# First layer of a four-part transformer kernel: the attention mask added through a spare row of keys and queries instead of by mask products

## The chip, the cores and the metric

One core of one Trainium2 chip. The metric is the device time of one launch in microseconds (us), the median of several runs. The kernel's program is written out engine by engine: TensorE (PE, with its weight loads as PEld), VectorE (DVE), ScalarE (ACT), GpSimd (POOL) and SyncE (SP, which only issues DMAs), tied by semaphores.

## The reference, cut to what matters

```python
# x: (64, 128, 256), context: (64, 128, 192), context_mask: (64, 128) of bool
def _L0_xattn_ref(x, context, context_mask, Wq, Wk, Wv, Wo):      # 16 heads of 16
    q = (x @ Wq).reshape(B, N, HEADS, hd).transpose(0, 2, 1, 3)
    k = (context @ Wk).reshape(B, M, HEADS, hd).transpose(0, 2, 1, 3)
    v = (context @ Wv).reshape(B, M, HEADS, hd).transpose(0, 2, 1, 3)
    scores = jnp.einsum('bhid,bhjd->bhij', q, k) * scale
    scores = jnp.where(context_mask[:, None, None, :], scores, max_neg)
    attn = jax.nn.softmax(scores, axis=-1)
    out = jnp.einsum('bhij,bhjd->bhid', attn, v)
    return out.transpose(0, 2, 1, 3).reshape(B, N, DIM) @ Wo

x = x + _L0_xattn_ref(_layernorm(x, axis=-1), ctx_768, mask_BxS2_bf1, ...)
x = x + _L0_ffn_ref(_layernorm(x, axis=-1), ...)     # 8 experts, a router with a capacity
x = x + _L1_xattn_ref(_layernorm(x, axis=-1), ctx_768, ...)
x = x + _L1_ffn_ref(_layernorm(x, axis=-1), ...)
```

## The kernel before

The program has three phases: the first layer's attention with the router (`phase_first_layer`), the experts, and the second layer. Only the first phase is touched.

It runs 32 jobs of two batch rows. The 16 heads lie in two halves u of 128 rows. In a half, each strip r of 32 rows holds two heads: an even one in rows 0 to 15 of the strip and an odd one in rows 16 to 31. The keys of a job are therefore written twice by DVE (`K^`, L518 and L519): `kE` with the odd heads' rows zeroed and `kO` with the even heads' rows zeroed, so that a product over the whole strip against the common queries `qT` (`Q^`, L515, scaled by 0.25) gives one head's scores.

One score round (`S0` for the first batch row of a job, `S1` for the second) fills four PSUM tiles, one for each strip r, of four heads x 128 keys. It begins with four mask products (L657): a row of ones against the mask row, 512 columns of bf16, which put 0 or minus 2^127 in the tile. Then come 16 products of queries and keys (L666), added on top. The mask row is made by DVE (`mk`, L508) for four jobs at a time, 1024 columns, from the mask's bytes.

After a round, DVE takes the row maxima (`x`, L501), ACT the exponentials and sums (`e`, L445), DVE the reciprocal (`i`, L504), POOL multiplies (`n`, L394), PE turns the result (`T`, L676; T1.0, T0.0 and so on: batch row, then first or second pair of strips), ACT copies it out (L451), and PE multiplies it with the values (`A`, L687) and with Wo (`O`, L643). Beside it runs the layer norm of a later job: DVE's statistics (`st`, L472 and L478), POOL's `rs` (L373, L375) and `nm` (L380), PE's turn `Tx` (L629) and DVE's copy. A second norm (`st1`, `rs1`, `nm1`, `Tn`) feeds the router (`L`, `r.sh`, `r.oh`, `r.n`), which works every fourth job, and POOL's `put` sends rows out by indirect DMA (L421).

The order on each engine is a table written by hand (`FIRST_PE_ORDER` and so on), repeated once an iteration; `name:s` stands for the piece of job k - s in iteration k. Of DVE's table the end matters here: `... S0.x0 S0.x1 S0.x3 V^ L^ r.sh mk:-1 st:-1 S0.x2 Tn^`, and then the next turn's `r.oh S0.i0 K^`. POOL's is `rs nm rs1 S0.n0 nm1` and then seven `n` and `put`. Product tiles go round four PSUM banks: a product waits until what stood in its bank four fills earlier has been copied out (`free_bank`).

Iterations are told apart by k here. Every fourth one (k = 3, 7, ..., 27) has `mk`, from 7 on together with `r.sh` and followed by `r.oh`; these are called router iterations.

Of the kernel before, what the change touches and what calls it, by code (L numbers as in the profile page):

```python
# [36 lines left out]
def consts_array():  # L37

    i = np.arange(P)
    parts = [np.eye(P), i[:, None] <= i[None, :], np.ones((P, P)),  # L40
             (i % 32 < 16)[:, None], (i % 32 >= 16)[:, None],
             np.broadcast_to(np.arange(8), (P, 8)), np.full((P, 2), -0.5),
             np.full((P, 2), 1e-5), np.full((P, 2), 1e-6)]
# [121 lines left out]
def phase_first_layer(nc, io, scratch, keep, cst, consts_in, cell, w1_first):  # L165
# [67 lines left out]
    with ExitStack() as es:  # L233
        def sb(name, shape, dt=F32):
            return es.enter_context(nc.sbuf_tensor("a_" + name, [P] + shape, dt))
# [363 lines left out]
        def _(pe):  # L599
# [1047 lines left out]
```

## Time and profile before

| | |
|---|---|
| median of 3 runs | 4100.9 us (4100.56 to 4101.86) |
| the profiled execution | 4101.14 us, with a span of 4099.0 us |
| busy over the span | PE 98%, DVE 58%, ACT 64%, POOL 47% |
| first layer | to about 640 us of the span |
| S0's mask round of job 0, of job 31 | starts at 21.23 us, at 597.51 us |

A row of a timeline gives the start in us from the span's start, the length in us, the engine, line and operation, what is written and read, the number of instructions merged, and in brackets the idle time of the engine ahead of it with what ended it. PE time is modelled for matmuls in a pipeline, so a busy PE is not PE at its peak. The granted clock of TensorE is 1.00 at 2.4 GHz and 0.50 at 1.2 GHz.

### The profile page before, as it was taken

What the parts mean: (1) busy time and instruction counts of PE and PEld (TensorE: products, weight loads), DVE (VectorE), ACT (ScalarE), POOL (GpSimd) and SP (SyncE); (2) the same over time, 40 slices, a digit from 0 to 9 for tenths busy, and PEclk for the clock granted to TensorE, in tenths of its full rate; (3) what the DMA queues carried; (4) which work ended last, traced back from release to release, by engine and by line L of the source; (5) the groups of instructions that cost most, each with busy time, mean ns of one, the idle gap of its engine ahead of it and who ended that gap; (6) DMA issues with size and microseconds to landing.
All of it is one profiled execution on the core that took longest, in us unless ns stands there. A gap on an engine that the chain in (4) does not pass through costs nothing.

```text
span 4099.0 us, 100758 instructions
## 1 busy us (share of the span) xinstructions
PE 4001.1 (98%) x38276; PEld 3406.3 (83%) x38276; DVE 2391.6 (58%) x6184; ACT 2622.6 (64%) x11786; POOL 1930.3 (47%) x2011
## 2 busy tenths in 40 slices
PE   8999998999999999999999999999999999999997
PEld 6888886668888888888888888888888888888886
DVE  5777772016556566666666666666665565666553
ACT  6888881115666666666666666666666666666664
POOL 5888883013444444444444444444444444444443
PEclk9999999999999999999999999999999999999999
DMA  3232214421000000000000000000000000000000
GB/s 104 70 96 72 65 53 135 155 95 40 14 12 14 17 14 14 13 14 14 15 15 13 14 13 13 15 18 12 13 12 12 12 12 12 12 12 12 7 4 9
DMA packets 117866, 129.73 MB, mean 32 GB/s; under 512 B 12006, under 2 KB 110676, under 8 KB 117264
## 3 DMA queue, kind: packets, MB, share of 16 engines
q1 hardware_dynamic: 105648, 109.80, 8.4%
q0 software_dynamic: 6144, 8.43, 0.7%
q8 instruction: 311, 5.10, 0.5%
q10 hardware_dynamic: 5600, 5.07, 0.4%
q14 instruction: 163, 1.34, 0.1%
HBM read 89.68 MB, written 41.94 MB: 32 GB/s over the span
## 4 chain that ended last, share of the span: by engine, by line
PE 76%; DVE 1%; ACT 0%; issue 0%; POOL 0%; POOLq 0%; ACTq 0%
PE c_product L1422 37%; PE c_product L1433 15%; PE c_product L1481 10%; PE c_scores L1471 7%; PE c_product L1504 5%; PE c_product L1492 2%; DVE c_qT L1277 1%; PE c_product L1410 1%; ACT c_probs L1234 0%; PE c_product L1541 0%; ACT c_front_probs L1234 0%; DVE c_nodes L1277 0%; DVE c_neg_max L1286 0%; POOL c_probs L1188 0%; DVE c_nodes L1348 0%
## 5 line engine op out<-in xcount | busy, mean ns | idle before, releaser
L1188 POOL TENSOR_TENSOR c_probs<-c_probs,c_row_inv 128x512 f32<-128x512 f32 x768 | 794.9, 1043 | 1390.4 <-DVE c_row_inv L1289 1384.4
L1234 ACT ACTIVATE c_probs<-c_scores,c_neg_max 128x128 f32<-128x128 f32 x3072 | 1084.3, 407 | 354.1 <-DVE c_neg_max L1286 354.0
L1422 PE MATMUL c_product<-c_nodes,cell_w 128*128 128x256 f32 x4352 | 1067.0, 383 | 4.9 <-DVE c_nodes L1277 3.1
L1422 PEld LDWEIGHTS c_product<-c_nodes,cell_w 128*128 128x128 f32 x4352 | 795.8, 190 | 125.1 <-DVE c_nodes L1277 11.9
L1234 ACT ACTIVATION_READ_ACCUMULATOR c_probs<-c_scores,c_neg_max 128x1 f32 x3072 | 758.5, 247 | 0.0
L1286 DVE TENSOR_REDUCE c_neg_max<-c_scores 128x4 f32<-128x512 f32 x1024 | 658.2, 679 | 169.5 <-PE c_scores L1471 161.7
L1240 ACT COPY c_probsT<-c_product 128x512 f32<-128x512 f32 x768 | 419.8, 600 | 462.2 <-PE c_product L1481 458.2
L1234 ACT ACTIVATE c_front_probs<-c_scores,c_neg_max 128x128 f32<-128x128 f32 x1024 | 364.7, 394 | 170.2 <-DVE c_neg_max L1286 170.2
L1433 PE MATMUL c_product<-cell_w,c_nodes 128*128 128x256 f32 x1792 | 430.1, 380 | 0.0
L445 ACT ACTIVATE a_probs<-a_scores,a_neg_max 128x128 f32<-128x128 f32 x1024 | 361.2, 399 | 84.0 <-DVE a_neg_max L501 83.3
L1481 PE MATMUL c_product<-consts_sb,c_probs 128*128 128x128 f32 x3072 | 404.0, 275 | 5.4 <-POOL c_probs L1188 5.4
L1481 PEld LDWEIGHTS c_product<-consts_sb,c_probs 128*128 128x128 f32 x3072 | 355.3, 141 | 46.9 <-POOL c_probs L1188 7.3
L1188 POOL TENSOR_TENSOR c_front_probs<-c_front_probs,c_row_inv 128x512 f32<-128x512 f32 x256 | 270.0, 1056 | 258.5 <-DVE c_row_inv L1289 256.9
L1433 PEld LDWEIGHTS c_product<-cell_w,c_nodes 128*128 128x128 f32 x1792 | 328.8, 190 | 39.1 <-issue 0.6
L1289 DVE RECIPROCAL c_row_inv<-c_row_sum 128x4 f32<-128x4 f32 x1024 | 167.9, 169 | 329.3 <-ACT c_probs L1234 225.4
L1422 PE MATMUL c_product<-c_oT,cell_w 128*128 128x256 f32 x1280 | 329.2, 380 | 0.0
L394 POOL TENSOR_TENSOR a_probs<-a_probs,a_row_inv 128x512 f32<-128x512 f32 x256 | 258.8, 1041 | 28.6 <-DVE a_row_inv L504 28.6
L1422 PEld LDWEIGHTS c_product<-c_oT,cell_w 128*128 128x128 f32 x1280 | 242.6, 190 | 35.1 <-DVE c_oT L1277 2.4
L1277 DVE TENSOR_SCALAR c_oT<-c_product,cell_b 128x256 f32<-128x256 f32 x384 | 167.9, 479 | 140.1 <-PE c_product L1504 139.2
L1277 DVE TENSOR_SCALAR c_qT<-c_product,cell_b 128x256 f32<-128x256 f32 x384 | 166.3, 474 | 136.4 <-PE c_product L1422 134.8
L445 ACT ACTIVATION_READ_ACCUMULATOR a_probs<-a_scores,a_neg_max 128x1 f32 x1024 | 244.9, 239 | 0.0
L1234 ACT ACTIVATION_READ_ACCUMULATOR c_front_probs<-c_scores,c_neg_max 128x1 f32 x1024 | 238.7, 233 | 0.0
(167 smaller groups left out, 6501.6 us busy)
## 6 DMA issues: line engine op xcount, KB each, us to landing
e_w<-in_L_ffn_w SPq DMA_DIRECT2D x12, 1024.0 KB, 6.1
a_x<-in_x SPq DMA_DIRECT2D x32, 256.0 KB, 2.9
a_ctxT<-in_ctx_pairsT SPq DMA_DIRECT2D x32, 256.0 KB, 3.1
x<-a_x SPq DMA_DIRECT2D x32, 256.0 KB, 2.1
xn<-a_xn SPq DMA_DIRECT2D x32, 256.0 KB, 2.2
c_routed<-xn SPq DMA_DIRECT2D x32, 256.0 KB, 2.7
c_x<-x SPq DMA_DIRECT2D x32, 256.0 KB, 3.1
c_ctxT<-in_ctx_pairsT SPq DMA_DIRECT2D x32, 256.0 KB, 2.8
```

The costliest lines, as they stand in the source:

```text
L394: nc.gpsimd.tensor_tensor(p, p, rinv[:, j % 2, b, r].unsqueeze(2).broadcast_to([P, 4, T]), ALU.mult).then_inc(norm_made, 1)
L445: a = nc.scalar.activation(pr[:, j % 2, b, r, k], S[r][:, k], ACT.Exp, bias=nmax[:, j % 2, b, r, k:k + 1], accum_out=rsum[:, j % 2, b, r, ...
L1188: nc.gpsimd.tensor_tensor(e, e, rinv[:, i, r].unsqueeze(2).broadcast_to([P, 4, T]), ALU.mult).then_inc(norm_made, 1)
L1234: a = nc.scalar.activation(probs(n)[:, r, k], S[r][:, k], ACT.Exp, bias=nmax[:, i, r, k:k + 1], accum_out=rsum[:, i, r, k:k + 1])
L1240: nc.scalar.copy(probsT(n)[:, int(n[-1])], bank(n, j)[:]).then_inc(pT_made, 1)
L1277: k = V.tensor_scalar(dst[:, u], m[:, u], bias[:, u:u + 1], scalar, ALU.add, *([then] if then else []))
L1286: V.tensor_reduce(nmax[:, i, r], S[r][:], AX.X, ALU.max, negate=True).then_inc(max_made, 1)
L1422: i = T_.matmul(m[:, u], w[:, k, u * P:(u + 1) * P], src[:, k], start=n == 0, stop=n == last)
L1433: i = T_.matmul(m[:, b], src[:, k, b * T:(b + 1) * T], w[:, k], start=n == 0, stop=n == len(steps) - 1)
L1471: i = T_.matmul(S[r][:, k], q[e, u, b * T:(b + 1) * T], w[e, u, b * T:(b + 1) * T], start=True, stop=True)
L1481: i = T_.transpose(m[:, k], probs(name)[:, r, k], ident)
L1504: i = T_.matmul(m[32 * r:32 * r + 32, u, b * T:(b + 1) * T], va[:, group(c), b, h:h + 32], pT[:, group(c), r, k], start=True, stop=True)
```

## The change

The score products carry the mask. In the strips of `kE`, rows 16 to 31 were zero; now row 16 holds the mask row (0, or minus 2^127 where a key is masked), and a separate copy of the queries, `qE`, holds 1 in that row. For `kO` and `qO` the row is 0. `Q^` thus writes the queries twice, with two scalar columns each, and `K^` multiplies and adds the mask row in one instruction (scalar_tensor_tensor). The four mask products are gone from each round, and the wait for the exponentials of the round before stands at the first of the score products. `mk` now writes two row sets of 512 columns, for two jobs at a time (`MASK_JOBS` 2 in place of 4), each with two scalar columns; its DMAs are half as large and twice as many.

```diff
+    for row in (16, 0):
+        spare = (i % 32 == row)[:, None]
+        parts += [spare * NEG, ~spare * 0.25, spare]
...
-    MASK_JOBS, SENDS, RING = 4, 3, 3
+    MASK_JOBS, SENDS, RING = 2, 3, 3
...
-                    V.tensor_scalar(mkb[:, g % 2], mku[:, g % 2], 1.0, NEG, ALU.subtract, ALU.mult).then_inc(mask_made, 1)
+                    for h in range(2):
+                        spare = cst[:, C_SPARE + 3 * h:C_SPARE + 3 * h + 1]
+                        k = V.tensor_scalar(mkr[:, g % 2, h], mku[:, g % 2], spare, spare, ALU.mult, ALU.subtract)
+                    k.then_inc(mask_made, 1)
...
-                    V.tensor_scalar(qT[:, o], product(n, j), 0.25, None, ALU.mult).then_inc(prod_used, 1)
+                    m = product(n, j)
+                    for h, q in enumerate((qE, qO)):
+                        c = C_SPARE + 3 * h + 1
+                        k = V.tensor_scalar(q[:, o], m, cst[:, c:c + 1], cst[:, c + 1:c + 2], ALU.mult, ALU.add)
+                    k.then_inc(prod_used, 1)
...
-                    V.tensor_scalar(kE[:, o], m, cst[:, C_EVEN:C_EVEN + 1], None, ALU.mult)
-                    V.tensor_scalar(kO[:, o], m, cst[:, C_ODD:C_ODD + 1], None, ALU.mult).then_inc(prod_used, 1)
+                    dve.wait_ge(mask_made, j // MASK_JOBS + 1)
+                    t0 = j % MASK_JOBS * W2
+                    for h, (a, c) in enumerate(((kE, C_EVEN), (kO, C_ODD))):
+                        k = V.scalar_tensor_tensor(out=a[:, o], in0=m, scalar=cst[:, c:c + 1], op0=ALU.mult, op1=ALU.add,
+                                                   in1=mkr[:, j // MASK_JOBS % 2, h, t0:t0 + W2].unsqueeze(1).broadcast_to([P, 2, W2]))
+                    k.then_inc(prod_used, 1)
...
-                    pe.wait_ge(mask_made, j // MASK_JOBS + 1)
-                    for r in range(ROWS):
-                        if (n, j) in round_before:
-                            n0, j0 = round_before[n, j]
-                            pe.wait_ge(exp_made, n_exp[f"{n0}.e{r}", j0])
-                        g = slice(32 * r, 32 * r + 32)
-                        off = (PAIR * (j % MASK_JOBS) + b) * T
-                        T_.matmul(S[r][:], one_row[g],
-                                  mkb[g, j // MASK_JOBS % 2, off:off + T].unsqueeze(1).broadcast_to([32, 4, T]),
-                                  start=True, stop=False)
                     landed("Q", j)
                     landed("K", j)
                     for k in range(4):
-                        u, w = k // 2, (kE, kO)[k % 2]
+                        u, q, w = k // 2, (qE, qO)[k % 2], (kE, kO)[k % 2]
                         for r in range(ROWS):
+                            if k == 0 and (n, j) in round_before:
+                                n0, j0 = round_before[n, j]
+                                pe.wait_ge(exp_made, n_exp[f"{n0}.e{r}", j0])
                             g = slice(32 * r, 32 * r + 32)
-                            i = T_.matmul(S[r][:, k], qT[g, o, u, b * T:(b + 1) * T], w[g, o, u, b * T:(b + 1) * T],
-                                          start=False, stop=k == 3)
+                            i = T_.matmul(S[r][:, k], q[g, o, u, b * T:(b + 1) * T], w[g, o, u, b * T:(b + 1) * T],
+                                          start=True, stop=True)
```

On PE, in iteration 9, before: the turns `T`, then round `S0` of job 9 with its four mask products, then the values of the same job (`a_wv`).

```order
L676 MATMUL a_product<-consts_sb,a_probs 128x128 x16
L657 MATMUL a_scores<-a_mask_add,a_one_row 128x512 x4
L666 MATMUL a_scores<-a_kT_even,a_qT 128x128 x4
L666 MATMUL a_scores<-a_kT_odd,a_qT 128x128 x4
L666 MATMUL a_scores<-a_kT_even,a_qT 128x128 x4
L666 MATMUL a_scores<-a_kT_odd,a_qT 128x128 x4
L643 MATMUL a_product<-a_wv,a_ctxT 128x256 x4
```

And the same place now, with the lines of the changed program.

```order
L676 MATMUL a_product<-consts_sb,a_probs 128x128 x16
L666 MATMUL a_scores<-a_kT_even,a_qT_even 128x128 x4
L666 MATMUL a_scores<-a_kT_odd,a_qT_odd 128x128 x4
L666 MATMUL a_scores<-a_kT_even,a_qT_even 128x128 x4
L666 MATMUL a_scores<-a_kT_odd,a_qT_odd 128x128 x4
L650 MATMUL a_product<-a_wv,a_ctxT 128x256 x4
```

The first score products now stand right behind the turns; the 16 products keep their number and order.

On DVE, at the end of the table in iteration 9, before: the maxima of `S0`, the values (`V^`), the router's logits (`L^`), then the statistics `st` of a later job and what follows.

```order
L501 TENSOR_REDUCE a_neg_max<-a_scores 128x4 x3
L523 COPY a_v_even_odd<-a_product 128x8x2x16 x2
L549 TENSOR_TENSOR a_logits<-a_product,a_b_switch 128x16
L472 BN_STATS a_stats<-a_x 128x6 x2
L478 BN_AGGR a_mean_var<-a_stats 128x2 x2
L501 TENSOR_REDUCE a_neg_max<-a_scores 128x4
L535 COPY a_xn1T<-a_product 128x512
```

And now, in the changed program.

```order
L498 TENSOR_REDUCE a_neg_max<-a_scores 128x4 x3
L531 COPY a_v_even_odd<-a_product 128x8x2x16 x2
L557 TENSOR_TENSOR a_logits<-a_product,a_b_switch 128x16
L507 TENSOR_SCALAR a_mask_rows<-a_mask_u,consts_sb 128x512 x2
L474 BN_STATS a_stats<-a_x 128x6 x2
L480 BN_AGGR a_mean_var<-a_stats 128x2 x2
L498 TENSOR_REDUCE a_neg_max<-a_scores 128x4
L543 COPY a_xn1T<-a_product 128x512
```

The pair of mask instructions has come in ahead of `st`, in an iteration that had no `mk`: with two jobs to a group it stands in k = 1, 5, 9, ..., 29 too, as well as in k = 3, 7, ..., 27 as before.

## Rows read from the trace of the kernel before

**Rows 1.** Window, S0 to S0: length; PE, PEld, DVE, ACT, POOL busy; clock, DMA.
```profile
279.28:297.07 17.79, 17.57 (x217) 15.17 (x216) 13.37 (x37) 15.47 (x73) 16.70 (x19) 1.00 0.26 73
```

**Rows 2.** Timeline of PE in the iteration from 279.28 us.
```profile
295.61 1.53 PE L676 MATMUL a_product<-consts_sb,a_probs 128*128 128x128 f32 x12 [0.22 <-POOL a_probs L394]
297.07 0.39 PE L657 MATMUL a_scores<-a_mask_add,a_one_row 32*128 32x512 bf16 x4
297.30 0.39 PE L666 MATMUL a_scores<-a_kT_even,a_qT 32*128 32x128 f32 x8
```

**Rows 3.** Timeline of POOL in the same iteration.
```profile
284.59 0.19 POOL L373 TENSOR_TENSOR a_var_eps<-a_mean_var,consts_sb 128x2 f32<-128x2 f32 x1 [0.28 <-DVE a_mean_var L478]
285.76 2.43 POOL L380 TENSOR_SCALAR a_xn<-a_x,a_mean_var,a_rstd 128x256 f32<-128x256 f32 x2 [0.18 <-POOL a_rstd L375]
...
292.52 7.02 POOL L394 TENSOR_TENSOR a_probs<-a_probs,a_row_inv 128x512 f32<-128x512 f32 x7
```

**Rows 4.** Timeline of DVE in the same iteration.
```profile
280.60 1.89 DVE L501 TENSOR_REDUCE a_neg_max<-a_scores 128x4 f32<-128x512 f32 x3 [0.99 <-PE a_scores L666]
283.48 0.74 DVE L472 BATCH_NORM_STATS2 a_stats<-a_x 128x6 f32<-128x256 f32 x2
...
286.42 0.75 DVE L518 TENSOR_SCALAR a_kT_even<-a_product,consts_sb 128x512 f32<-128x512 f32 x1 [0.65 <-PE a_product L636]
...
288.82 0.69 DVE L501 TENSOR_REDUCE a_neg_max<-a_scores 128x4 f32<-128x512 f32 x1 [0.91 <-PE a_scores L666]
...
295.00 0.69 DVE L528 TENSOR_TENSOR a_x<-a_product,a_x 128x512 f32<-128x512 f32 x1 [0.94 <-PE a_product L643]
```

**Rows 5.** Timelines of PEld and DVE: S0 of jobs 2 to 4, and iteration 3's `mk`.
```profile
58.65 0.10 PEld L657 LDWEIGHTS a_scores<-a_mask_add,a_one_row 32*128 32x128 bf16 x4 [0.17 <-issue]
76.15 0.10 PEld L657 LDWEIGHTS a_scores<-a_mask_add,a_one_row 32*128 32x128 bf16 x4 [0.17 <-issue]
80.08 0.68 DVE L508 TENSOR_SCALAR a_mask_add<-a_mask_u 128x1024 bf16<-128x1024 uint8 x1
80.67 0.74 DVE L472 BATCH_NORM_STATS2 a_stats<-a_x 128x6 f32<-128x256 f32 x2
94.25 0.10 PEld L657 LDWEIGHTS a_scores<-a_mask_add,a_one_row 32*128 32x128 bf16 x4 [0.17 <-issue]
```

**Rows 6.** The same place in a router iteration, with POOL's `put`.
```profile
301.12 0.99 POOL L421 DMA_INDIRECT buf<-a_xn,slots  x1 [0.30 <-issue]
301.79 0.83 DVE L508 TENSOR_SCALAR a_mask_add<-a_mask_u 128x1024 bf16<-128x1024 uint8 x1
```

**Rows 7.** DVE by line, tile and shape: busy us, mean ns of one, idle before.
```profile
L1313 DVE TENSOR_SCALAR c_front_kT_even<-c_product,c_bk,consts_sb 128x256 f32<-128x256 f32 x64 | 34.4, 538 | 5.8 <-PE c_product L1422 5.8
L518 DVE TENSOR_SCALAR a_kT_even<-a_product,consts_sb 128x512 f32<-128x512 f32 x32 | 23.8, 743 | 14.2 <-PE a_product L636 14.2
L515 DVE TENSOR_SCALAR a_qT<-a_product 128x512 f32<-128x512 f32 x32 | 22.0, 688 | 17.9 <-PE a_product L636 17.9
```

**Rows 8.** DVE by line: ns min/median/max, first and last start.
```profile
L1271 DVE TENSOR_SCALAR c_xn<-c_x,c_mean_var,c_rstd x64: 402/410/1117, 954.8 to 3937.5; 128x256 f32<-128x256 f32 x64
L1296 DVE SCALAR_TENSOR_TENSOR c_x<-c_routed,gates,c_x x64: 452/478/1266, 908.9 to 3782.8; 128x256 f32<-128x256 f32 x64
L528 DVE TENSOR_TENSOR a_x<-a_product,a_x x32: 657/692/692, 57.0 to 626.6; 128x512 f32<-128x512 f32 x32
```

**Rows 9.** PE in two router iterations, and the granted clock of the second.
```profile
309.80 1.96 PE L687 MATMUL a_product<-a_probsT,a_v_even_odd 128*32 128x128 f32 x64 [1.78 <-DVE a_kT_odd L519]
383.90 3.06 PE L687 MATMUL a_product<-a_probsT,a_v_even_odd 128*32 128x128 f32 x64 [1.78 <-DVE a_kT_odd L519]
383.00:389.00 6.00, 5.10 (x73) 4.61 (x74) 4.92 (x14) 4.29 (x24) 5.08 (x5) 0.72 0.30 95
```

**Rows 10.** Start of the phase, DVE and PE.
```profile
10.25 0.69 DVE L508 TENSOR_SCALAR a_mask_add<-a_mask_u 128x1024 bf16<-128x1024 uint8 x1 [5.11 <-DMA a_mask_u<-in_mask_BxS_bf]
22.09 0.80 PE L666 MATMUL a_scores<-a_kT_even,a_qT 32*128 32x128 f32 x8 [0.24 <-DVE a_qT L515]
```

More of the change, by code:

```diff
@@ L43, in consts_array @@
              np.full((P, 2), 1e-5), np.full((P, 2), 1e-6)]
+    for row in (16, 0):
+        spare = (i % 32 == row)[:, None]
+        parts += [spare * NEG, ~spare * 0.25, spare]
     return np.concatenate([np.asarray(a, np.float32) for a in parts], 1)
-C_ID, C_TRI, C_ONE, C_EVEN, C_ODD, C_IOTA, C_HALF, C_EPS5, C_EPS6, C_END = \
-    0, 128, 256, 384, 385, 386, 394, 396, 398, 400
+C_ID, C_TRI, C_ONE, C_EVEN, C_ODD, C_IOTA, C_HALF, C_EPS5, C_EPS6, C_SPARE, C_END = \
+    0, 128, 256, 384, 385, 386, 394, 396, 398, 400, 406
 BANKS = 4
@@ L244, in phase_first_layer @@
         ct = sb("ctxT", [2, 2, W2])
-        mku, mkb = sb("mask_u8", [2, MASK_JOBS * W2], U8), sb("mask_add", [2, MASK_JOBS * W2], BF16)
-        one_row = sb("one_row", [P], BF16)
+        mku, mkr = sb("mask_u8", [2, MASK_JOBS * W2], U8), sb("mask_rows", [2, 2, MASK_JOBS * W2], BF16)
         stats, mv = sb("stats", [2, PAIR, 6]), sb("mean_var", [2, 2, PAIR, 2])
         veps, rstd = sb("var_eps", [2, 2, PAIR]), sb("rstd", [2, 2, PAIR])
-        qT = sb("qT", [2, 2, W2])
+        qE, qO = sb("qT_even", [2, 2, W2]), sb("qT_odd", [2, 2, W2])
         kE, kO = sb("kT_even", [2, 2, W2]), sb("kT_odd", [2, 2, W2])
@@ L270, in phase_first_layer @@
         m_in = [sem(f"mask_in{p}") for p in range(2)]
-        v_zeroed, ones_made, mask_made = sem("v_zeroed"), sem("ones_made"), sem("mask_made")
+        v_zeroed, mask_made = sem("v_zeroed"), sem("mask_made")
         small_in = sem("small_in")
@@ L483, in chain @@
                 dve.wait_ge(step, t_step.up())
-            for r in range(ROWS):
-                V.memset(one_row[32 * r:32 * r + 32], 0.0)
             dve.wait_ge(consts_in, 16)
             chain(V.memset(before[:, 0], 0.0))
-            for r in range(ROWS):
-                k = V.memset(one_row[32 * r:32 * r + 1], 1.0)
-            k.then_inc(ones_made, 1)
             chain(V.tensor_scalar(i8[:], cst[:, C_IOTA:C_IOTA + E], float(E), None, ALU.subtract))
@@ L602, in _ @@
             pe.wait_ge(consts_in, 16)
-            pe.wait_ge(ones_made, 1)
             def landed(n, j):
@@ L649, in _ @@
                     b = int(n[1])
-                    pe.wait_ge(mask_made, j // MASK_JOBS + 1)
-                    for r in range(ROWS):
-                        if (n, j) in round_before:
-                            n0, j0 = round_before[n, j]
-                            pe.wait_ge(exp_made, n_exp[f"{n0}.e{r}", j0])
-                        g = slice(32 * r, 32 * r + 32)
-                        off = (PAIR * (j % MASK_JOBS) + b) * T
-                        T_.matmul(S[r][:], one_row[g],
-                                  mkb[g, j // MASK_JOBS % 2, off:off + T].unsqueeze(1).broadcast_to([32, 4, T]),
-                                  start=True, stop=False)
                     landed("Q", j)
```

## The prediction

> **What bounds the kernel now.** The change touches the first layer alone, so the busy shares of the whole span say little. I first read one turn of the order tables, from the mask round of S0 in job 14 to that of job 15: 17.79 us, of which PE is busy 17.57, POOL 16.70, ACT 15.47 and DVE 13.37 [rows 1]. By that PE is the bound, and 64 rounds of mask products are a gain. The waits say otherwise, and the reader should follow them once around the loop.
>
> PE does wait, ahead of the twelve turns at 295.61, and what ends the wait is POOL's `n` [rows 2]. Back along POOL: `n` belongs to a stretch of seven that starts at 292.52, behind `nm` at 285.76 and `rs` at 284.59, with no idle time but POOL's own 0.18; and `rs` had waited 0.28 us for DVE's statistics [rows 3]. Those statistics (`st`, 283.48) stand behind the three maxima, `V^` and `L^` on DVE, and the first maximum, at 280.60, waited for S0's products [rows 4]. The products stand behind the mask round, which stands behind the turns [rows 2]. So there is a ring: S0's scores, DVE to `st`, POOL from `rs` to the third of the seven `n`, PE's turns, S0's scores of the next job. Each link starts when the one before ends, so an edit counts by what it adds to this ring or takes from it; the rest is slack.
>
> The trace has a test of this. In iteration 3 `mk` ran without any router work: it put `st` off by 80.67 - 80.08 = 0.59 us, and the turn from S0 of job 3 to S0 of job 4 took 94.25 - 76.15 = 18.10 us, against 76.15 - 58.65 = 17.50 for the turn before [rows 5]. What was added on DVE ahead of `st`, though PE had nothing more to do, came out at the end one for one.
>
> **The change, part by part.**
>
> Mask rounds. In S0 the mask round starts at 297.07 and the first product at 297.30 [rows 2]: 0.23 us on the ring. S1's rounds are not on it: they lie on PE between S0 and the turns, where PE ends up waiting for POOL anyway, and they are worth nothing. The first ring turns are still filling, and S0 of job 0 waits for its queries, so I count jobs 3 to 31: 29 x 0.23 = -6.7 us. The gain cannot be much larger: `rs` waits only 0.28 us for `st` [rows 3], and behind that wait stands POOL's own work. It could be half, if loading the first products' weights, now hidden under the mask round, shows. Bounds: 29 x 0.11 to 29 x 0.27, -3.2 to -7.8.
>
> The mask rows, `mk`. Now a pair of 512 columns with two scalar columns each, and twice as often. Cost of one: 512 columns from PSUM without a scalar column take 688 ns (L515), with one 743 (L518), so a scalar column costs 55; with two such columns 256 columns take 538 (L1313), so 256 columns more are 743 + 55 - 538 = 260 and the fixed part 688 - 520 = 168 [rows 7]. The old `mk`, 1024 columns in 680 ns, is then 168 + 512: half of the 1040 that this rate asks, so bytes to bf16 within SBUF run at twice the rate. Do two scalar columns keep that rate? L1271, 256 columns within SBUF with two of them, has a median of 410 [rows 8], and 168 + 130 + 110 = 408, so yes. One new instruction: 168 + 256 + 110 = 534 ns. Back to back each starts some 0.09 before the last one's end (80.08 + 0.68 against 80.67, rows 5), so a pair puts `st` off by 0.89 us. While POOL's `put` is out, `mk` took 0.83 in place of 0.68 [rows 5, 6], so 0.15 more: 1.04.
>
> It counts in two ways. In k = 1, 5, 9, ..., 29 there was no `mk`: 2 x 0.89 (before `put` begins) + 6 x 1.04 = +8.0 us. In the seven iterations that had one, the pair replaces 0.59 (or 0.74 under `put`): 7 x 0.30 = +2.1. Bounds for the pair: 0.65, if the scalar columns cost nothing (2 x 424 - 2 x 90 ns = 0.67), and 1.43, if they cost the double rate (2 x 798 - 2 x 90). Over 15 places each 0.1 us of it is 1.5 us: +6.5 to +18.
>
> Queries, `Q^`. Twice 168 + 520 + 110 = 798 ns in place of 688: 0.82 us more on DVE. Behind it stand a reciprocal and `O^`, which sat idle 0.94 us for PE [rows 4]: hidden, with 0.1 to spare. The bank that it frees is wanted four fills later, by the second four of the twelve turns at 295.61 [rows 2], after `O^` has begun. Without that cover it would cost up to 0.8 a turn. At the start there is no cover: the first product of job 0 waits for `Q^` [rows 10], and `st` of job 0 waits for `mk`. +0.8 + 0.3 = +1.1 us; bounds 0.5 to 1.7, since the mask's DMA, for which `mk` waits, is also half as large.
>
> Keys, `K^`. The only scalar_tensor_tensor in the trace (L1296, 256 columns, one scalar column) takes 452 at best [rows 8]; a tensor_scalar would by the figures above take 168 + 260 + 55 = 483. So one read with a second tensor costs no more, and I take 0. In plain iterations there is 0.65 idle before it and 0.91 behind [rows 4]; in the router iterations the product `A` on PE waits 1.78 us for it [rows 9], so 0.05 either way on each of two instructions in seven iterations is +-0.7.
>
> DMAs: eight mask loads more on SP, each asked for two jobs ahead; none is on the ring. The memsets of the row of ones go away in a stretch where DVE waits for its constants.
>
> **Sum.** -6.7 + 8.0 + 2.1 + 1.1 + 0 = +4.5 us against the profiled execution's 4101.14: 4105.6. The median of the runs shown is 0.2 lower, so 4105.4. Bounds: -7.8 + 6.5 + 0.5 - 0.7 = -1.5, and -3.2 + 18 + 1.7 + 0.7 = +17. A difference under 0.2% (8.2 us) is not told apart from no change here.
>
> **A rule against the change.** The old `mk` got slower by 0.15 us beside `put` [rows 5, 6], so DVE and POOL do meet there. The Trainium skill, "SBUF — State Buffer", section "Who interferes with whom", says that a VectorE instruction within SBUF in a mode that uses both ports holds the pair that it shares with GpSimd, and that whichever comes second blocks fully. By that rule each new `mk` may block, or be blocked by, one `put` of 0.99 us [rows 6]; the rows agree as far as 0.15.
>
> **Rivals.**
>
> 1. *PE is the bound after all* (faster). All 64 rounds then pay 0.23: -14.7, with +1.1 at the start, 4087.3. PE's 17.57 of 17.79 speaks for it [rows 1], the wait for POOL in every turn and iteration 3 against it [rows 2, 5]. Chance 0.08.
>
> 2. *The mask pair is dear* (slower). At the single rate a pair takes 1.43 + 0.15: 8 x 1.58 + 7 x 0.87 = 18.7, so 18.7 - 6.7 + 1.1 = +13: 4114. Held up by a whole `put` instead, it takes 0.89 + 0.99, 0.84 more than I count, in the 11 iterations with `put`: +9.2, 4115. It turns the verdict when the pair is 0.25 us above my 0.89 to 1.04. Against it: L1271's 410. Chance 0.15.
>
> 3. *`K^` meets POOL* (slower). `K^` runs at 286.42 under POOL's `nm` [rows 3, 4], and L1296, whose tensors are all in SBUF, has a maximum of 1266 [rows 8]. If reading the mask row makes `K^` hold POOL for one instruction a turn, 31 x 0.74 = +23: 4128. Against it: L528, PSUM plus one SBUF tensor, never left 692 [rows 8]. Chance 0.06.
>
> 4. *The clock*. In router iterations PE waits 1.78 us, and `A` then takes 1.96 us at one time and 3.06 at another, when the granted clock was 0.72 in the window, that is partly at 1.2 GHz [rows 9]. The new `mk` lengthens that wait by 0.3, and turns without mask products have PE idle more. Two more iterations at the low level cost 2 x 1.1: 4107.6; four fewer give 4101. Chance 0.11, nearly all within the bound.
>
> **The numbers.** My forecast, 4105.4, has 0.60, with its own range 4099 to 4111; the four rivals 0.40. Range for 8 in 10: it leaves out PE as the bound, `K^` at POOL's cost and the dearest pairs: 4097 to 4115. Faster by over 0.2%: rival 1, and 0.01 of the rest, 0.09. Slower: rivals 2 and 3, and 0.06 of the forecast and the clock, 0.27. Within: 0.64.
>
> **What would show it.** In the profile after: plain turns (S0 to S0) at 17.56 in place of 17.79; turns k = 9, 13, ... near 18.6; `mk` as pairs near 0.53 us each; `O^` still waiting for PE behind two `Q^` near 0.80; `K^` near 0.74; POOL's `nm` unchanged at 2.43. If plain turns stay at 17.79, the ring is not closed through the mask round; if they shrink by 0.45, PE bounds; if `st` moves and the turn does not, POOL has slack that I do not see; if `K^` or `nm` grows, it is rival 3.

## The result, and the profile after

The changed kernel takes 4108.8 us (median of 11 runs, 4102.5 to 4114.6), the kernel before 4101.2 (11 runs beside it): a ratio of 1.0021, interval 1.0013 to 1.0029. In a second set of runs (e5 below) it took 4109.2 us, ratio 1.0020 (1.0011 to 1.0029). The change costs some 8 us, and 3.4 more than the 4105.4 forecast.

The profiled execution (4114.6 us, span 4112.8) is the longest of the eleven. Its loop is read first, by windows from S0 to S0; the columns are those of [rows 1].

```profile
398.42:416.33 17.91, 17.55 (x209) 15.07 (x209) 14.58 (x39) 15.38 (x73) 17.09 (x19) 1.00 0.25 88
416.33:435.12 18.79, 17.46 (x210) 14.71 (x209) 14.94 (x37) 15.70 (x73) 16.71 (x19) 1.00 0.21 70
435.12:452.81 17.69, 17.35 (x210) 15.07 (x209) 13.95 (x35) 15.48 (x73) 16.71 (x19) 1.00 0.21 69
452.81:473.88 21.07, 17.90 (x213) 15.22 (x212) 18.82 (x58) 15.81 (x74) 16.53 (x19) 1.00 0.15 49
```

These are k = 20 to 23: a turn behind a router iteration, one with a new `mk`, a plain one, and a router turn. Before, the first three were alike at 17.79 [rows 1], and a router turn took 20.73 at the full clock. So one kind of turn got shorter, by 0.10, and three got longer, by 0.12, 1.00 and 0.34.

PE, plain turn (answers to [rows 2]), and PEld in the turn before it:

```profile
433.66 1.53 PE L676 MATMUL a_product<-consts_sb,a_probs 128*128 128x128 f32 x12 [0.34 <-POOL a_probs L396]
435.12 0.50 PE L666 MATMUL a_scores<-a_kT_even,a_qT_even 32*128 32x128 f32 x8
435.44 0.40 PE L666 MATMUL a_scores<-a_kT_odd,a_qT_odd 32*128 32x128 f32 x8
435.66 0.40 PE L666 MATMUL a_scores<-a_kT_even,a_qT_even 32*128 32x128 f32 x8
```

```profile
416.33 0.31 PEld L666 LDWEIGHTS a_scores<-a_kT_even,a_qT_even 32*128 32x128 f32 x8 [0.17 <-issue]
```

The first group of products now takes 0.32 us to the next where the others take 0.22: its weights are loaded as it starts, and no mask product hides that. PE's wait for POOL ahead of the twelve turns is still there, and longer (0.34, before 0.22).

DVE in the turn with the new `mk` (answers to [rows 4, 6]):

```profile
420.42 1.19 DVE L507 TENSOR_SCALAR a_mask_rows<-a_mask_u,consts_sb 128x512 bf16<-128x512 uint8 x2
421.53 0.73 DVE L474 BATCH_NORM_STATS2 a_stats<-a_x 128x6 f32<-128x256 f32 x2
...
430.79 0.81 DVE L518 TENSOR_SCALAR a_qT_even<-a_product,consts_sb 128x512 f32<-128x512 f32 x1 [0.52 <-PE a_product L643]
431.52 0.80 DVE L518 TENSOR_SCALAR a_qT_odd<-a_product,consts_sb 128x512 f32<-128x512 f32 x1
...
432.52 0.69 DVE L536 TENSOR_TENSOR a_x<-a_product,a_x 128x512 f32<-128x512 f32 x1
```

The pair puts `st` off by 421.53 - 420.42 = 1.11 us, and the turn is 18.79 - 17.69 = 1.10 longer than a plain one: one for one. `O^` follows the second write of the queries almost at once; the 0.94 us of idle time is used up, as reckoned.

POOL: the first row is in a router iteration, the second behind it, the third in the turn with `mk`, the fourth as in [rows 3].

```profile
397.22 4.03 POOL L396 TENSOR_TENSOR a_probs<-a_probs,a_row_inv 128x512 f32<-128x512 f32 x4 [0.46 <-DVE a_row_inv L501]
...
403.81 0.22 POOL L375 TENSOR_TENSOR a_var_eps<-a_mean_var,consts_sb 128x2 f32<-128x2 f32 x1
...
422.64 0.19 POOL L375 TENSOR_TENSOR a_var_eps<-a_mean_var,consts_sb 128x2 f32<-128x2 f32 x1 [1.27 <-DVE a_mean_var L480]
...
423.80 2.43 POOL L382 TENSOR_SCALAR a_xn<-a_x,a_mean_var,a_rstd 128x256 f32<-128x256 f32 x2 [0.18 <-POOL a_rstd L377]
```

With `mk`, `rs` waits 1.27 us for the statistics. Behind a router iteration it doesn't wait at all: POOL itself is late there.

DVE by line and shape (busy us, mean ns), and the least, median and greatest duration of `mk`:

```profile
L518 DVE TENSOR_SCALAR a_qT_odd<-a_product,consts_sb 128x512 f32<-128x512 f32 x32 | 25.7, 802 | 0.0
...
L525 DVE SCALAR_TENSOR_TENSOR a_kT_odd<-a_product,consts_sb,a_mask_rows 128x512 f32<-128x512 f32 x32 | 23.7, 742 | 0.0
```

```profile
L507 DVE TENSOR_SCALAR a_mask_rows<-a_mask_u,consts_sb x32: 528/541/744, 10.7 to 571.8; 128x512 bf16<-128x512 uint8 x32
```

**What the clock did.** Windows of 100 us from S0 of job 31, and of the last 50 us; the last but two numbers of a row are the granted clock, the DMA share follows. First the kernel before, then the changed one in its two traces.

```profile
597.50:697.50 100.00, 80.18 (x550) 63.13 (x550) 36.62 (x122) 24.46 (x89) 42.07 (x44) 0.88 0.33 108
4049.00:4099.00 50.00, 28.94 (x224) 21.73 (x224) 15.14 (x37) 16.53 (x74) 14.34 (x14) 0.82 0.03 11
```

```profile
603.70:703.70 100.00, 79.57 (x520) 62.04 (x520) 37.13 (x122) 24.48 (x89) 42.06 (x44) 0.83 0.33 107
4062.80:4112.80 50.00, 29.84 (x189) 21.37 (x187) 13.38 (x34) 16.25 (x74) 14.34 (x14) 0.76 0.03 11
```

```profile
602.00:702.00 100.00, 79.62 (x537) 62.27 (x536) 36.75 (x122) 24.51 (x89) 42.15 (x44) 0.88 0.33 108
4057.50:4107.50 50.00, 29.93 (x189) 21.45 (x187) 13.45 (x34) 16.28 (x74) 14.34 (x14) 0.76 0.03 11
```

All work behind S0 of job 31 is the same in both kernels, but for the mask products of the last job, yet it takes 4099.0 - 597.5 = 3501.5 us before, and 3509.1 and 3505.5 in the two traces of the changed kernel, in the order of the clocks. In the loop it went the other way: of the six router turns k = 7 to 27 the trace of before has four with a stretch at 1.2 GHz (22.07 in place of 20.7, granted clock 0.92 over the turn), the changed kernel one (22.14).

The account of the first trace, from S0 to S0. The 0.11 of the mask rounds is the difference of the plain turns, taken for all 30:

| | forecast | measured |
|---|---|---|
| start (S0 of job 1) | +1.1 | +1.8 (second trace: +0.3) |
| mask rounds gone | -6.7 | -3.3 (30 turns x 0.11) |
| `mk` in k = 1, 5, 9, ..., 29 | +8.0 | +7.6 (0.1, 0.9, 6 x 1.10) |
| router turns k = 3, 7, ..., 27, mask round taken off | +2.1 | +2.9 (0.31, 6 x 0.44) |
| turns behind a router iteration | 0 | +1.3 |
| clock in the loop | - | -4.0 (3 turns x 1.35) |
| behind S0 of job 31, clock | - | +7.6 (second trace: +4.0) |
| sum | +4.5 | +13.9 (spans: 13.8) |

### The profile page after: what moved, and what is told of

Its sections match the earlier page's. It is cut to its first block, busy times and chain, and to the rows that moved or that the text cites. A ratio compares the mean times of both kernels' runs of the same rounds, so it can differ in the third digit from the quotient of the medians.

```text
span 4112.8 us, 100270 instructions
## 1 busy us (share of the span) xinstructions
PE 4000.2 (97%) x38020; PEld 3401.1 (83%) x38020; DVE 2429.9 (59%) x6232; ACT 2628.5 (64%) x11786; POOL 1930.9 (47%) x2011
## 4 chain that ended last, share of the span: by engine, by line
PE 76%; DVE 1%; ACT 0%; issue 0%; POOL 0%; POOLq 0%; ACTq 0%
PE c_product L1422 36%; PE c_product L1433 15%; PE c_product L1481 10%; PE c_scores L1471 7%; PE c_product L1504 5%; PE c_product L1492 2%; DVE c_qT L1277 1%; PE c_product L1410 1%; ACT c_probs L1234 0%; PE c_product L1541 0%; ACT c_front_probs L1234 0%; DVE c_nodes L1277 0%; DVE c_neg_max L1286 0%; POOL c_probs L1188 0%; DVE c_nodes L1348 0%
## 5 line engine op out<-in xcount | busy, mean ns | idle before, releaser
L1277 DVE TENSOR_SCALAR c_kT<-c_product,cell_b 128x256 f32<-128x256 f32 x384 | 167.2, 477 | 122.1 <-PE c_product L1422 122.0
```

Source lines behind the costliest of these rows:

```text
L1277: k = V.tensor_scalar(dst[:, u], m[:, u], bias[:, u:u + 1], scalar, ALU.add, *([then] if then else []))
```

## The experiments

The theory is the ring of the prediction: what is added to or taken from PE's S0 round or DVE ahead of `st` comes out one for one in the plain turns, and work beside it costs nothing. The rivals are PE as the bound, and the clock as the whole difference. Lengths of turns below are worked out from the start of PE's first row of S0 in neighbouring jobs; router turns are those at the full clock. In e1 the only one of these is k = 7, which took 20.60 in the kernel before, so its 20.46 is 0.14 less and not 0.27.

| run | median us | ratio to before, interval | plain | k = 9, 13, ... | behind router | router | S0 of job 0 |
|---|---|---|---|---|---|---|---|
| before | 4101.2 | - | 17.79 | 17.79 | 17.79 | 20.73 | 21.23 |
| changed | 4108.8 | 1.0021, 1.0013 to 1.0029 | 17.69 | 18.78 | 17.91 | 21.06 | 23.64 |
| e1 no mask | 4101.0 | 0.9996, 0.9987 to 1.0005 | 17.68 | 17.68 | 17.68 | 20.46 | 21.73 |
| e2 S1 twice | 4100.8 | 0.9997, 0.9988 to 1.0006 | 17.79 | 17.79 | 17.79 | 20.73 | 20.88 |
| e3 S0 twice | 4104.5 | 1.0008, 0.9999 to 1.0017 | 18.02 | 18.02 | 18.02 | 20.81 | 20.50 |
| e4 mk moved | 4100.0 | 0.9996, 0.9987 to 1.0005 | 17.68 | 17.99 | 17.91 | 20.32 | 22.47 |
| e5 again | 4109.2 | 1.0020, 1.0011 to 1.0029 | 17.68 | 18.79 | 17.91 | 21.06 | 22.96 |
| e6 Q once | 4104.3 | 1.0011, 1.0002 to 1.0020 | 17.68 | 18.79 | 17.68 | 20.92 | 22.56 |
| e7 mk for four | 4104.9 | 1.0014, 1.0005 to 1.0023 | 17.68 | 17.67 | 17.91 | 21.60 | 23.44 |
| e8 mk on ACT | 4089.8 | 0.9973, 0.9963 to 0.9983 | 17.68 | 17.68 | 17.91 | 20.02 | 20.17 |
| e9 and Q split | 4089.5 | 0.9972, 0.9961 to 0.9983 | 17.69 | 17.69 | 17.88 | 20.02 | 20.54 |
| e10 before, mk on ACT | 4082.3 | 0.9960, 0.9946 to 0.9974 | 17.80 | 17.80 | 17.80 | 19.99 | 13.72 |
| e11 mk moved, f32 | 4097.7 | 0.9995, 0.9985 to 1.0004 | 17.68 | 17.99 | 17.91 | 20.32 | 22.51 |
| e12 mask first | 4087.4 | 0.9968, 0.9956 to 0.9980 | 17.68 | 17.67 | 17.87 | 20.01 | 18.79 |

**e1, the mask products left out of the kernel before.**

```diff
-                        T_.matmul(S[r][:], one_row[g],
-                                  mkb[g, j // MASK_JOBS % 2, off:off + T].unsqueeze(1).broadcast_to([32, 4, T]),
-                                  start=True, stop=False)
...
-                                          start=False, stop=k == 3)
+                                          start=True, stop=True)
```

> The kernel before with the mask products left out of both rounds (so the scores are not masked), all else kept: queries once, mask row still made. Base 4101.2 us. Ring, with the weight load of the first score products showing as in the changed kernel (0.10 us saved a turn, 29 to 31 turns): -3 us, 4098, plain turns 17.69. Ring as first counted (0.23 a turn): -6.7, 4094.5, plain turns 17.56. PE is the bound (64 rounds of 0.23): -14.7, 4086.5, plain turns 17.34.

The plain turn falls to 17.68: 0.11, as in the changed kernel and not 0.23. PE shows the same first group as there (0.33 to the next):

```profile
277.73 0.50 PE L663 MATMUL a_scores<-a_kT_even,a_qT 32*128 32x128 f32 x8
278.06 0.40 PE L663 MATMUL a_scores<-a_kT_odd,a_qT 32*128 32x128 f32 x8
```

The median shows no gain: 4100.95 against 4100.69 for the kernel before beside it, where 3 less was expected. In this trace five of the six router turns k = 7 to 27 have a stretch at half clock (22.07), and the work behind S0 of job 31 takes 3505.6 in place of 3501.5, which is more than the gain of the turns. PE as the bound would have shown plain turns of 17.34.

**e2 and e3, the mask products of one round written twice.** The diff is that of e2 (S1); e3 has `b == 0` (S0).

```diff
-                        T_.matmul(S[r][:], one_row[g],
...
-                                  start=True, stop=False)
+                        for again in range(2 if b == 1 else 1):
+                            T_.matmul(S[r][:], one_row[g],
...
+                                      start=True, stop=b == 1 and again == 0)
```

> The kernel before with each of S1's four mask products written twice, which lengthens PE's S1 round by some 0.22 us. Ring: S1 lies between S0 and the turns, where PE ends up waiting for POOL, so the plain turn stays at 17.79 and the time at 4101 (within 1 us or so; PE's wait ahead of the twelve turns, 0.22 before, shrinks toward 0). PE is the bound: 32 x 0.22 = +7, 4108, plain turns 18.0.

> The kernel before with each of S0's four mask products written twice. Ring: S0 is on it, so +0.22 a turn, 31 turns: +6.8, 4108, plain turns 18.0. PE is the bound: the same +7. If S0's mask round is not on the ring either (POOL has slack that the waits do not show): 0. It is to be read against the run with S1's products doubled.

The same 0.22 us of PE costs nothing in S1 (turns 17.79) and 0.23 a turn in S0 (18.02):

```profile
280.14 0.62 PE L658 MATMUL a_scores<-a_mask_add,a_one_row 32*128 32x512 bf16 x8
280.58 0.40 PE L667 MATMUL a_scores<-a_kT_even,a_qT 32*128 32x128 f32 x8
```

This settles ring against PE. The median of e3 rose by 3.8 and not 6.8. In its trace the router turns at the full clock took only 0.08 more (20.81), so there the S0 round is not on the ring for its whole length, and two of the six, not four, had a stretch at half clock.

**e4, `mk` moved on DVE to where it waits for S0.**

```diff
-O^:2 S0.i3:1 S1.i2:1 st1:2 S0.i2:1 S0.x0:0 S0.x1:0 S0.x3:0 V^:0 L^:4 r.sh:4 mk:-1 st:-1 S0.x2:0 Tn^:3
+O^:2 S0.i3:1 S1.i2:1 st1:2 S0.i2:1 mk:-1 S0.x0:0 S0.x1:0 S0.x3:0 V^:0 L^:4 r.sh:4 st:-1 S0.x2:0 Tn^:3
```

> The changed kernel with the pair of mask instructions moved from ahead of the statistics to ahead of the first maximum of S0, where DVE waits for PE. Base 4108.8 us. Ring: in k = 1, 5, 9, ... the idle time there is 1.57 us and takes the pair's 1.19, so these turns fall from 18.78 to 17.69: 8 x -1.09 = -8.7; in router iterations 0.53 is idle there, so 1.11 becomes 0.66: 7 x -0.45 = -3.1; together -11.9, 4096.9. Clock (the changed kernel is longer because PE falls to the low level more often, not by its DVE work): no change, 4108.8 within 2. PE is the bound: no change.

It took 8.8 us off, where 11.9 was expected; so DVE's work ahead of `st` is the cost, and the clock is not all of it. The router turns fell by 0.74, more than the 0.45 expected, but the turns k = 9, 13, ... stay at 17.99, not 17.69. First DVE there, then POOL, then `mk` by least, median and greatest duration:

```profile
409.78 2.41 DVE L507 TENSOR_SCALAR a_mask_rows<-a_mask_u,consts_sb 128x512 bf16<-128x512 uint8 x2
412.11 1.87 DVE L498 TENSOR_REDUCE a_neg_max<-a_scores 128x4 f32<-128x512 f32 x3
```

```profile
405.70 7.39 POOL L396 TENSOR_TENSOR a_probs<-a_probs,a_row_inv 128x512 f32<-128x512 f32 x7
```

```profile
L507 DVE TENSOR_SCALAR a_mask_rows<-a_mask_u,consts_sb x32: 541/1256/1381, 9.5 to 558.8; 128x512 bf16<-128x512 uint8 x32
```

Under POOL's multiplications the second `mk` of a pair takes 1256 ns and the first 620 to 1381; the two ahead of POOL's first work take 546 and 541. POOL's seven take 7.39 in place of 7.02.

**e5, the changed kernel again.**

> The changed kernel once more, unchanged, for a second trace of it and as the base of the runs beside it. Ring: turns at the full clock as in the first trace (17.69 plain, 18.78 in k = 9, 13, ..., 17.91 behind a router iteration, 21.06 router), whatever the total. Clock: if the tail of the phase and the end run at the high level this time, the profiled execution is near 4103 to 4106 in place of 4114.6, with the same turns.

The turns are the same to 0.02 us; the profiled execution took 4109.3, nearer the median but not 4103 to 4106: the clock of the tail was 0.88 in place of 0.83, that of the end 0.76 again.

**e6, the second write of the queries left out.**

```diff
-                    for h, q in enumerate((qE, qO)):
+                    for h, q in enumerate((qE,)):
...
-                        u, q, w = k // 2, (qE, qO)[k % 2], (kE, kO)[k % 2]
+                        u, q, w = k // 2, qE, (kE, kO)[k % 2]
```

> The changed kernel with the second write of the queries left out (all heads read the first copy, so the odd heads' queries are wrong by their spare row). Base: the changed kernel, 4108.8 us. Ring with Q^ hidden but for the start and the turn behind a router iteration: -0.8 at the start, 17.91 to 17.69 in 7 turns (-1.5): 4106.5. Q^ hidden altogether but for the start: -0.8, 4108.0, turns unchanged. Q^ on the ring in every turn: 31 x -0.8 = -25, 4084.

The turns behind a router iteration go to 17.68, as expected; the router turns lose 0.14 too. The median lies 4.9 below e5, of which the turns explain 5 x 0.23 + 0.1 + 6 x 0.14 = 2.1; router turn k = 7, here at the full clock (20.81 for 22.14), 1.2 more, and the work behind S0 of job 31 took 1.9 less (3503.5 for 3505.4).

**e7, `mk` for four jobs at a time.**

```diff
-    MASK_JOBS, SENDS, RING = 2, 3, 3
+    MASK_JOBS, SENDS, RING = 4, 3, 3
...
-                        k = V.tensor_scalar(mkr[:, g % 2, h], mku[:, g % 2], spare, spare, ALU.mult, ALU.subtract)
+                        k = V.tensor_scalar(mkr[:, h], mku[:, g % 2], spare, spare, ALU.mult, ALU.subtract)
```

> The changed kernel with mask rows made for four jobs at a time, in one buffer: a pair of 1024 columns in router iterations only. Base 4108.8 us. Ring: the eight turns k = 1, 5, 9, ... fall from 18.78 to 17.7 (-8.7), in router iterations the pair grows from 1.1 to about 1.6 (7 x +0.5 = +3.5), start +0.5: about -4.7, 4104. If mk is not what makes those turns long: no change in them.

The turns came as expected: 18.79 to 17.67 (k = 1, which had cost next to nothing, gave 0.2), router turns 0.54 longer. The median is 4.3 less than e5.

**e8, `mk` on ScalarE.**

```diff
-S1.e1:1 S1.e3:1 S1.e2:1 T1^0:1 T1^1:1 T0^0:1 T0^1:1 S0.e0:0 S0.e1:0 S0.e3:0 r.ex:4 T1^2:1 S0.e2:0 T1^3:1
+S1.e1:1 S1.e3:1 S1.e2:1 T1^0:1 T1^1:1 T0^0:1 T0^1:1 mk:-1 S0.e0:0 S0.e1:0 S0.e3:0 r.ex:4 T1^2:1 S0.e2:0 T1^3:1
...
+                        k = nc.scalar.activation(mkr[:, g % 2, h], mku[:, g % 2], ACT.Identity,
+                                                 bias=cst[:, c + 3:c + 4], scale=cst[:, c:c + 1])
```

> The changed kernel with the pair of mask instructions on ScalarE, ahead of the exponentials of S0, where it waits 1.12 us for DVE. Base 4108.8 us. Ring, and the place before the first maximum cost 0.36 because DVE and POOL met there: no DVE work is left ahead of the statistics, so the turns k = 9, 13, ... fall to 17.69 and the router turns by 0.9: 8 x -1.09 - 7 x 0.9 = -15, 4094, if the pair fits in ACT's wait. If ACT's pair takes over 1.2 us, the exponentials come later and the plain turns with it grow by the rest. Clock as the cause: no change.

The turns k = 5, 9, ..., 29 fall to 17.68 and the router turns to 20.02, by 1.04. The eighth, k = 1, took 21.50 at a granted clock of 0.84 (17.33 in e5; 17.39 at 1.00 in e9, with `mk` in the same place). The median is 19.4 below e5, more than the 15 expected, and 10.3 below the kernel before. Of the difference to e5, 4.0 lies behind S0 of job 31 in the two traces (3501.4 for 3505.4, granted clock of the last 50 us 0.82 for 0.76). One instruction takes 831 ns on ACT, a pair 1.5 us, longer than the 1.12 us of waiting. The exponentials start 0.17 later in the turns that have it (2.09 us behind S0 in place of 1.92), and yet these turns are no longer than the plain ones: that delay stays hidden.

**e9, the same with a reciprocal between the two writes of the queries.**

```diff
-r.oh:5 S0.i0:1 K^:0 S0.i1:1 S1.x0:1 Tx^:0 S1.x1:1 S1.x3:1 S1.i0:1 A^:2 r.n^:5 S1.x2:1 S1.i1:1 Q^:0 S1.i3:1
+r.oh:5 S0.i0:1 K^:0 S0.i1:1 S1.x0:1 Tx^:0 S1.x1:1 S1.x3:1 S1.i0:1 A^:2 r.n^:5 S1.x2:1 S1.i1:1 Qe:0 S1.i3:1 Q^:0
```

> The changed kernel with mk on ScalarE, as in the run before, and one reciprocal of S1 moved between the two writes of the queries. Base 4089.8 us (4100.1 for the kernel before beside it). Ring: in router iterations POOL waits 0.47 us for that reciprocal behind the second write; without the wait POOL's put ends earlier, and the turn behind a router iteration falls from 17.91 to 17.69: 6 or 7 x -0.22 = -1.5, 4088.3. If POOL has other late work there: no change, 4089.8.

It came out otherwise: 17.88. POOL's wait went on to the next reciprocal, behind `O^`, two multiplications later:

```profile
456.10 2.04 POOL L396 TENSOR_TENSOR a_probs<-a_probs,a_row_inv 128x512 f32<-128x512 f32 x2 [1.26 <-DVE a_row_inv L511]
458.56 3.04 POOL L396 TENSOR_TENSOR a_probs<-a_probs,a_row_inv 128x512 f32<-128x512 f32 x3 [0.42 <-DVE a_row_inv L511]
```

**e10, the kernel before with its own `mk` on ScalarE.** The edit is that of e8, with one instruction of 1024 columns and the mask products kept.

> The kernel before, mask products and all, with its one mask instruction for four jobs on ScalarE in the same place as in the run with the changed kernel. It tells how much of that run's gain (4089.8 against 4100.1) is the place of mk and how much the spare row. Ring: 7 iterations lose 0.59 to 0.74 us of DVE ahead of the statistics, -4.9, 4095.2, and the spare row is worth the rest, some 5 us less what its second write of the queries costs. If mk's place were all: 4090.

The lowest median of all: 4082.3 (5 runs, 4081.6 to 4088.0), against 4089.5 for e9 beside it, and 17.8 below the kernel before. Neither branch of the expectation had that. The traces divide a difference of 19.4 us (4099.0 to 4079.5) roughly so: 9.8 up to S0 of job 1 (41.30 to 31.46), 4.9 from DVE in the seven iterations with `mk` (the router turns fall by 0.74, as expected), and 5.0 because none of the router turns has the long stretch at half clock that four had before. Whether the move brought the last is not shown: e9, with `mk` on ACT too, has three router turns with such a stretch (21.2 to 21.6 in place of 20.02). S0 of job 0 starts at 13.72 in place of 21.23. DVE, then PE, and last PE's product of the queries in the kernel before:

```profile
5.45 0.75 DVE L479 BATCH_NORM_STATS2 a_stats<-a_x 128x6 f32<-128x256 f32 x2
...
9.74 0.75 DVE L521 TENSOR_SCALAR a_kT_even<-a_product,consts_sb 128x512 f32<-128x512 f32 x1 [3.25 <-PE a_product L639]
```

```profile
11.79 1.99 PE L639 MATMUL a_product<-a_xT,a_wq 128*128 128x256 f32 x8 [0.91 <-DVE a_xT L516]
...
14.57 0.50 PE L669 MATMUL a_scores<-a_kT_even,a_qT 32*128 32x128 f32 x8 [0.46 <-DVE a_qT L518]
```

```profile
17.52 3.78 PE L636 MATMUL a_product<-a_xT,a_wq 128*128 128x256 f32 x8 [0.78 <-DVE a_xT L513]
```

In [rows 10] `mk` stood on DVE until 10.25 waiting for the mask's DMA, with `st` of job 0 behind it, though its rows had come. On ACT that wait holds up nothing here: PE's product of the queries starts 5.7 us earlier. It also takes 1.99 us in place of 3.78, at a granted clock of 1.00 in place of 0.50, after PE had waited 0.91 and 0.53 us and not 0.78 and 6.31. With the spare row the wait counts wherever `mk` runs: the keys need the mask, and in e9 they wait for it until 13.28.

The run also repeats the prediction's test by iteration 3: without `mk` on DVE that turn falls from 18.09 to 17.50.

**e11, as e4 with mask rows in f32.**

```diff
-        mku, mkr = sb("mask_u8", [2, MASK_JOBS * W2], U8), sb("mask_rows", [2, 2, MASK_JOBS * W2], BF16)
+        mku, mkr = sb("mask_u8", [2, MASK_JOBS * W2], U8), sb("mask_rows", [2, MASK_JOBS * W2])
```

> The changed kernel with the pair moved ahead of the first maximum, as before, and its mask rows in f32 in place of bf16 (one buffer). There the pair took 2.41 us beside POOL's multiplications, 1.1 elsewhere. If DVE holds up POOL, and is held up, only in its faster mode for bf16: f32 takes 2 x 0.8 = 1.5 to 1.6 us a pair whatever POOL does, just fits in the 1.57 idle, and the turns k = 9, 13, ... fall from 18.0 to 17.7; against 4100.0 some -2. If DVE and POOL meet whatever the type: 2.4 or more, and 18.0 stays or grows.

The second case: f32 changes nothing. Least 533 ns, median 1256, turns 17.99:

```profile
L507 DVE TENSOR_SCALAR a_mask_rows<-a_mask_u,consts_sb x32: 533/1256/2698, 9.5 to 558.3; 128x512 f32<-128x512 uint8 x32
```

So the faster rate, and the meeting with POOL, don't hang on bf16. Its 2.3 us less than e4 lie within the runs' spread.

**e12, as e9 with the first mask's DMA ahead of the weights.**

```diff
             act.dma_start(cst[:], io["consts"]).then_inc(consts_in, 16)
+            act.dma_start(mku[:, 0], mask[0:2 * MASK_JOBS].rearrange("b t -> (b t)").partition_broadcast(P)).then_inc(m_in[0], 16)
             act.dma_start(wk[:], halves(io["L0_xattn_Wk_rows"])).then_inc(wk_in, 16)
             act.dma_start(wq[:], halves(io["L0_xattn_Wq"])).then_inc(wq_in, 16)
-            act.dma_start(mku[:, 0], mask[0:2 * MASK_JOBS].rearrange("b t -> (b t)").partition_broadcast(P)).then_inc(m_in[0], 16)
```

> The changed kernel with mk on ScalarE and the queries' writes parted, and the first mask's DMA issued right behind that of the constants, ahead of the weights. Base 4089.5 us. In that run the keys of job 0 wait for the mask rows until 13.28 us, and S0 of job 0 starts at 20.54 against 14.10 in the kernel before with mk on ScalarE (4082.3), whose keys need no mask. If that wait is what sets the start: S0 of job 0 at 15 to 16 us, 5 us less, 4084.5, and with turns 0.1 shorter the spare row then comes out level with 4082.3 within 3 us. If the weights, now half a microsecond later, or the rest of the DMAs set the start: 4089 and S0 of job 0 still at 20.

Some 2 of the 5 us came, and not through the keys. The pair starts at 8.92 where it started at 11.64 in e9, but now Wk is late, and the keys start at 13.12 in place of 13.28. ACT, PE, DVE:

```profile
8.92 1.52 ACT L465 ACTIVATE a_mask_rows<-a_mask_u,consts_sb 128x512 bf16<-128x512 uint8 x2
```

```profile
9.43 3.65 PE L646 MATMUL a_product<-a_ctxT,a_wk 128*128 128x256 f32 x8 [9.43 <-DMA a_wk<-in_L_xattn_Wk_rows]
```

```profile
13.12 0.75 DVE L528 SCALAR_TENSOR_TENSOR a_kT_even<-a_product,consts_sb,a_mask_rows 128x512 f32<-128x512 f32 x1 [7.71 <-PE a_product L646]
```

S0 of job 0 starts at 18.79 in place of 20.54. Of these 1.75 us the keys explain 0.16; the rest is PE's product of the queries, first in e9, then here:

```profile
15.34 3.58 PE L646 MATMUL a_product<-a_xT,a_wq 128*128 128x256 f32 x8 [4.81 <-DVE a_xT L516]
```

```profile
15.18 2.00 PE L646 MATMUL a_product<-a_xT,a_wq 128*128 128x256 f32 x8 [1.66 <-DVE a_xT L516]
```

The lengths are near those at the two clocks, 1.99 in e10 and 3.78 in the kernel before, but the granted clock over e9's product reads 1.00, so that this too was the clock is not shown. Whether the keys would start earlier with the mask early and Wk not late stays open: the run put one wait in place of the other.

The median, 4087.4, stays above the 4082.3 of e10 (13.72 for S0 of job 0 there, not the 14.10 of the expectation), but the intervals overlap, and two of e10's five runs took 4087.6 and 4088.0. The traces tell the two apart: up to S0 of job 1 the spare row costs 4.7 us (36.14 against 31.46), and from there to S0 of job 31 it gains 0.9 (545.6 against 546.5). So with `mk` off DVE in both, the change saves its 0.1 a turn and loses more at the start.

## Why the prediction was right, and where its terms were off

The mechanism held. The ring through S0, DVE's `st` and POOL was shown by e2 against e3, and by e7: what lies on it counts one for one, and S1's rounds count nothing.

*Mask rounds*, -6.7: half, -3.3. This term was mis-sized: 0.23 us a turn was counted, and 0.11 came. The prediction named the reason as a bound (the first products' weights show) and took the other end; e1 shows it without the rest of the change. The mask round had hidden a weight load, so its length was not its price.

*`mk`*, +8.0 and +2.1: 541 ns for 534, a pair puts `st` off by 1.11 where 1.04 was forecast. The new turns gave +7.6; k = 1 cost only 0.1, the ring being still loose there. Of the +2.9 in router turns, e6 puts 6 x 0.14 = 0.8 on the queries, which leaves 2.1.

*Queries*, 0 beyond the start: right in plain turns (e6: 17.68 with one write or two), wrong in router iterations and behind them, +1.3 and 0.8. The cover of 0.94 us was read in a plain turn [rows 4]; in a router iteration DVE runs late throughout, there is no such idle time, and POOL then begins the next turn late (403.81, no wait). That this lateness comes from the second write is shown by e6; that it comes by way of POOL's `put`, e9 was to show and did not. The price given for a lost cover, "up to 0.8 a turn", was an upper end; 0.37 came.

*Keys*, 0: right, 742 ns for 743, never held up, and `nm` still 2.43. *Start*, +1.1: +1.8 and +0.3 in two traces.

*Rivals.* PE as the bound fell with e2. The dear pair did not come about where `mk` stands, under `put`, but e4 found its price a few instructions away. The keys meeting POOL did not happen. The clock did, both ways: 4.0 us given back in the loop, 4 to 7.6 taken behind it. At the full clock the loop is 8.5 us longer (-3.3 + 7.6 + 2.9 + 1.3), where 3.4 was forecast. That the total is only 3.4 off is luck in part: the clock gave back some of the 5.1 in the loop, and both kernels' tails and router turns vary with it. The lower clock of the end is not the spare row's doing. e2, without it, ends at 0.76 as the changed kernel does, and e4, with it, at 0.82:

```profile
4049.50:4099.50 50.00, 29.92 (x189) 21.40 (x187) 13.46 (x34) 16.29 (x74) 14.34 (x14) 0.76 0.03 11
```

```profile
4045.30:4095.30 50.00, 29.08 (x224) 21.89 (x224) 15.05 (x37) 16.52 (x74) 14.35 (x14) 0.82 0.03 11
```

The work behind S0 of job 31 takes 3501.3 to 3501.6 in e4, e7, e8 and e9, which all have the spare row, as in the kernel before (3501.5), and 3505.6 and 3504.4 in e1 and e2, which do not. What decides between the two clocks in one execution stays open.

What the prediction did not see is where the time was to be had: it cited DVE's wait of 5.11 us for the mask's DMA [rows 10], used it for a term of 0.3, and did not ask what the start would be without it. e10 shows 7.5 us there, 5.7 of them the wait and 1.8 the clock of one product.

## What to carry to other kernels

Price a removed instruction by the time from the work ahead of it to the work behind it, not by its own length: what it had hidden comes to light. Read a cover in each kind of iteration, since slack in the plain one says nothing of the busy one. And an instruction that waits for a DMA stalls all that is queued behind it on its engine: moved to an engine off the critical ring, the same `mk` of the kernel before was worth 17.8 us, about half of it at the start and a quarter the clock. With the spare row on top and `mk` in that same place the medians came out 5 to 7 us behind that, because there the keys wait for the mask.

## What the runs showed of the hardware

DVE's byte conversion and POOL's multiplication, both within SBUF, hold each other up: in e4 541 ns became 1256, 0.72 more, less than one multiplication of 1.04 us. A pair cost POOL's seven multiplications 0.37, or 0.18 for each conversion. The Trainium skill, "SBUF — State Buffer", section "Who interferes with whom", says that DVE in a mode with two ports and GpSimd take turns for whole instructions, and that a DVE instruction with at most one input in SBUF outside such a mode doesn't meet GpSimd. The runs agree with the second: `K^`, whose other input is in PSUM, kept its 742 under `nm`. They agree with the first in that each delays the other, but POOL lost 0.18 and not the whole 0.54 of a conversion, so the turn by whole instructions is not shown. Under `put`, `mk` lost less (744 ns at most).

The rate doesn't need a 16-bit output: f32 took 533 at least in e11. The Trainium skill, "VectorE: DVE Perf Modes", section "What auto-detection actually checks", has such a mode, whatever the type, where a single source and the destination are in SBUF and their outermost dimensions are both even or equal, and e11 agrees; the expectation ahead of it did not follow that.

A DMA of 64 KB put ahead of Wk's 256 KB made PE wait for Wk until 9.43 us in e12; its first product of keys starts at 5.92 in e9, which has the same DMAs in the other order: 3.5 us. That is one trace; why so small a load cost so much is not shown.
